# GpSimd's angle reduction and weight rounding reordered, two token updates moved to ScalarE, value products placed around the norm

### What does this kernel compute?

```python
x = x + xattn0(layernorm(x), ctx)            # scores = (ctx Wq^T+bq)(ctx Wk^T+bk)^T, softmax, mixes the tokens
x = x + ffn0(layernorm(x))                   # every token: (gelu(h W1 + b1) W2 + b2) * sigmoid(h . rw + rb); the residual is h = layernorm(x)
#   (ffn0 adds onto its own normed input, and the outer x is added as well)
x = x + xattn1(layernorm(x), ctx, pos, pos)  # 32 heads of 16; k, v = ctx Wkv; q, k rotated by cos/sin of pos * freqs
x = x + ternary_linear(layernorm(x))         # weight rounded to {-1, 0, 1} * scale, plus bias
```

### Which lines change?

GpSimd takes the first two steps of the angle reduction before the first half of Wkv, and rounds the second half (values) right after the first norm's roots, ahead of the last angle steps. The shift of the raw tokens (xn) and the residual's scale and shift (x) go from GpSimd to ScalarE as activations with a bias (and scale); GpSimd now makes the negated shift with one three-operand operation. On TensorE the order around the norm goes from KP2, X2T0, VP0, VP1, X2T1 to VP0, X2T0, VP1, X2T1, KP2. ScalarE's and VectorE's programs are reordered to match: the gelu of each pair, the rounding of weight chunks, the key rotations and the rests of the hidden values are interleaved otherwise.

```diff
@@ -111,7 +111,7 @@
     order += [("KP", 0, 0), ("KP", 1, 1)]
     order += [("AT", k, 2 + k) for k in range(CT)]
     order += [("XM", 0, 6), ("XM", 1, 7)]
-    order += [("KP", 2, 6), ("X2T", 0, 2), ("VP", 0, 0), ("VP", 1, 1), ("X2T", 1, 4), ("VP", 2, 3), ("KP", 3, 7), ("VP", 3, 5)]
+    order += [("VP", 0, 0), ("X2T", 0, 2), ("VP", 1, 1), ("X2T", 1, 4), ("KP", 2, 6), ("VP", 2, 3), ("KP", 3, 7), ("VP", 3, 5)]
     order += [("F1", p, p % 4) for p in range(PAIRS_F)]
     order += [("F2", i, 5 - i) for i in range(T)]
     order += [("KT", n, 6 + n % 2) for n in range(2 * QUADS)]
@@ -478,13 +478,13 @@
             for k in range(1, CT):
                 mixing(1, k, (0, 1, 2))
 
-            keys_values("KP", 0, 2)
-            transpose_tokens("X2T", 1, 0)
             pe.wait_ge(wkv_hi, 2)
             pe.wait_ge(wkv_lo, 2)
             keys_values("VP", 1, 0)
+            transpose_tokens("X2T", 1, 0)
             keys_values("VP", 1, 1)
             transpose_tokens("X2T", 1, 1)
+            keys_values("KP", 0, 2)
 
             def hidden(p):
 
@@ -754,6 +754,9 @@
 
             for k in range(CT):
                 act.activation(atth[:, k, :], group(act, "AT", k), ACT.Copy).then_inc(at_hi, 1)
+            for i in range(T):
+                act.wait_ge(ln_shift, i + 1)
+                act.activation(xn[:, i, :], x[:, i, :], ACT.Identity, bias=shift[:, 0, i:i + 1]).then_inc(x_mid, 1)
             for i in range(2):
                 key_copy(i)
             act.wait_ge(angles, 14)
@@ -763,12 +766,16 @@
                 last = act.activation(dst[:, :, :, 1], a_, ACT.Sin)
                 last.then_inc(tables, 1)
             w1_round(1)
-            key_copy(2)
             round_tokens("X2T", 0, x2h, x2_hi)
             value_copy(0)
+            round_tokens("X2T", 1, x2h, x2_hi)
             act.activation(warm[:, 2:3], warm[:, 0:1], ACT.Gelu_apprx_tanh)
             value_copy(1)
-            round_tokens("X2T", 1, x2h, x2_hi)
+            key_copy(2)
+            for i in range(T):
+                act.wait_ge(ln_shift, T + i + 1)
+                act.wait_ge(ln_xn, i + 1)
+                act.activation(x[:, i, :], x[:, i, :], ACT.Identity, scale=gain[:, i:i + 1], bias=shift[:, 1, i:i + 1]).then_inc(x_res, 1)
 
             def gelu_pair(p):
                 c = p // 2
@@ -783,10 +790,6 @@
                     last = act.activation(g[:, c % 2, f % FPC, :], src[:, j * N:(j + 1) * N], ACT.Gelu_apprx_tanh, bias=b1[:, f:f + 1])
                 last.then_inc(emptied("F1", p), 1)
 
-            def gelu(c):
-                gelu_pair(2 * c)
-                gelu_pair(2 * c + 1)
-
             def key_stack(q):
                 for n in (2 * q, 2 * q + 1):
                     act.activation(kst[:, n, :], group(act, "KT", n), ACT.Copy).then_inc(emptied("KT", n), 1)
@@ -800,21 +803,22 @@
                 act.activation(sv[:, :, :, 1, :], src, ACT.Copy)
                 act.activation(sv[:, :, :, 0, :], src, ACT.Copy).then_inc(kst_hi, 1)
 
+            gelu_pair(0)
+            w1_round(2)
             value_copy(2)
-            gelu_pair(0)
             act.wait_ge(z_done, T)
             act.wait_ge(rb_half, 1)
             act.activation(ez[:], zr[:], ACT.Tanh, scale=0.5, bias=half_rb[:, 0:1]).then_inc(z_tanh, 1)
+            gelu_pair(1)
             key_copy(3)
-            gelu_pair(1)
+            w2_round(0)
+            gelu_pair(2)
             value_copy(3)
-            w2_round(0)
-            w1_round(2)
-            gelu(1)
+            w2_round(1)
+            gelu_pair(3)
             act.wait_ge(const_set, 1)
             key_round(0)
             key_round(1)
-            w2_round(1)
             w1_round(3)
             gelu_pair(4)
             key_stack(0)
@@ -988,12 +992,11 @@
                 dve.tensor_tensor(z, z, cosd[:, i].rearrange("p f e -> p (f e)").unsqueeze(1).to_broadcast([P, H, HD]),
                                   ALU.mult).then_inc(k_cos, 1)
 
-            w1_rest(0, slice(0, 1), False)
+            w1_rest(0, slice(0, 2), False)
             xm_add(0)
             ln_moments(1, 0)
-            w1_rest(0, slice(1, 2), False)
+            xm_add(1)
             ln_apply(1, 0)
-            xm_add(1)
             ln_moments(1, 1)
             w1_rest(0, slice(2, 3), False)
             ln_apply(1, 1)
@@ -1001,28 +1004,28 @@
             w1_rest(0, slice(3, 4))
             rest_tokens("X2T", 1, x2l, x2h, x2_hi)
 
+            def split_hidden(p):
+                wait_read(dve, "F1", p)
+                c, f = p // 2, slice(2 * p % FPC, 2 * p % FPC + 2)
+                dve.tensor_tensor(gl[:, c % 2, f, :], g[:, c % 2, f, :], f32(gh[:, c % 2, f, :]), ALU.subtract).then_inc(g_lo, 1)
+
             w1_rest(1)
             dve.wait_ge(ld["rw"], 16)
             for i in range(T):
                 dve.tensor_tensor_reduce(qn[:, i, :], xn[:, i, :], rw[:], 1.0, 0.0, ALU.mult, ALU.add, zr[:, i:i + 1]).then_inc(z_done, 1)
             rotate_keys(0)
+            split_hidden(0)
             rotate_keys(1)
+            split_hidden(1)
             dve.wait_ge(z_tanh, 1)
             dve.tensor_scalar(router[:], ez[:], 0.5, 0.5, ALU.mult, ALU.add).then_inc(router_done, 1)
-
-            def split_hidden(c):
-                for p in (2 * c, 2 * c + 1):
-                    wait_read(dve, "F1", p)
-                    f = slice(2 * p % FPC, 2 * p % FPC + 2)
-                    dve.tensor_tensor(gl[:, c % 2, f, :], g[:, c % 2, f, :], f32(gh[:, c % 2, f, :]), ALU.subtract).then_inc(g_lo, 1)
-
-            split_hidden(0)
+            rotate_keys(2)
+            rotate_keys(3)
             w2_rest(0)
             w1_rest(2)
-            rotate_keys(2)
-            split_hidden(1)
-            rotate_keys(3)
+            split_hidden(2)
             w2_rest(1)
+            split_hidden(3)
             w1_rest(3)
             w2_rest(2)
             dve.wait_ge(router_done, 1)
@@ -1030,13 +1033,15 @@
             for i in range(T):
                 dve.wait_ge(x_res, i + 1)
                 dve.scalar_tensor_tensor(x[:, i, :], b2[:], router[:, i:i + 1], x[:, i, :], ALU.mult, ALU.add).then_inc(x_b2, 1)
-            split_hidden(2)
+            split_hidden(4)
+            split_hidden(5)
 
             group(dve, "F1", 5)
             dve.memset(f32(qst[:].rearrange("p r a h n -> p (r a h n)")), 0.0).then_inc(qst_zero, 1)
             w1_rest(CHUNK_Q)
             w2_rest(3)
-            split_hidden(3)
+            split_hidden(6)
+            split_hidden(7)
             def ff_add(i):
 
                 dve.wait_ge(x_b2, i + 1)
@@ -1171,28 +1176,36 @@
                 pool.wait_ge(wkv_hi, half + 1)
                 pool.tensor_tensor(wkvl[:, :, c], wkv[:, :, c], f32(wkvh[:, :, c]), ALU.subtract).then_inc(wkv_lo, 1)
 
+            def reduce_angles(n, c):
+                pool.wait_ge(angles, 4 + 2 * n)
+                pool.tensor_scalar(turns[:, 1, :], turns[:, 0, :], c, 0.0, ALU.mult, ALU.add).then_inc(angles, 1)
+                pool.wait_ge(angles, 5 + 2 * n)
+                pool.tensor_tensor(both, both, turns[:, 1, :], ALU.subtract).then_inc(angles, 1)
+
+            def mean_shift(n, i):
+                pool.wait_ge(ln_rstd, T * n + i + 1)
+                pool.tensor_scalar(shift[:, n, i:i + 1], mv[:, n, i, 0:1], rstd[:, n, i:i + 1], -1.0, ALU.mult, ALU.mult).then_inc(ln_shift, 1)
+
+            reduce_angles(0, c1)
+            reduce_angles(1, c2)
             split_weights(0, "wk")
             pool.wait_ge(ld_w1[0], 16)
             pool.tensor_scalar(w1h[0][:], w1r[0][:], 1.0, 0.0, ALU.mult, ALU.add).then_inc(w1_his, 1)
             for i in range(T):
                 inverse_root(0, i)
             for i in range(T):
-                pool.wait_ge(ln_rstd, i + 1)
-                pool.tensor_tensor(shift[:, 0, i:i + 1], mv[:, 0, i, 0:1], rstd[:, 0, i:i + 1], ALU.mult).then_inc(ln_shift, 1)
-            for i in range(T):
-                pool.wait_ge(ln_shift, i + 1)
-                pool.tensor_scalar(xn[:, i, :], x[:, i, :], shift[:, 0, i:i + 1], 0.0, ALU.subtract, ALU.add).then_inc(x_mid, 1)
-            for n, c in enumerate((c1, c2, c3)):
-                pool.wait_ge(angles, 4 + 2 * n)
-                pool.tensor_scalar(turns[:, 1, :], turns[:, 0, :], c, 0.0, ALU.mult, ALU.add).then_inc(angles, 1)
-                pool.wait_ge(angles, 5 + 2 * n)
-                pool.tensor_tensor(both, both, turns[:, 1, :], ALU.subtract).then_inc(angles, 1)
+                mean_shift(0, i)
+            split_weights(1, "wv")
+            reduce_angles(2, c3)
             for n, (edge, op) in enumerate(((3.1415925, ALU.min), (-3.1415925, ALU.max))):
                 pool.wait_ge(angles, 10 + 2 * n)
                 pool.tensor_scalar(both, both, edge, 0.0, op, ALU.add).then_inc(angles, 2)
-            split_weights(1, "wv")
             for i in range(T):
                 inverse_root(1, i)
+            for i in range(T):
+                pool.wait_ge(ln_rstd, T + i + 1)
```

(13 more changed lines are left out.)

### Where does the old version spend its time?

The page is one execution under the profiler, slowest core; times in us unless marked ns, Lnnn a source line. Parts: engine busy times, 40 slices in busy tenths (PEclk is TensorE's granted clock), DMA queues, the critical chain, the costliest instruction groups (busy, mean ns, idle before and its releaser), DMA issues.

```text
span 187.1 us, 3876 instructions; the slowest of 8 cores (181.6 to 187.1 us)
## 1 busy us (share of the span) xinstructions
PE 168.3 (90%) x1389; PEld 139.4 (75%) x1389; DVE 130.6 (70%) x247; ACT 118.0 (63%) x244; POOL 83.8 (45%) x176
## 2 busy tenths in 40 slices
PE   7989891989995996799998999899999999999974
PEld 6666680769994895589885776788888888887763
DVE  0589770839529909589833297988998988958772
ACT  3256536253559069999847156998998998786120
POOL 3359989101770350151501287888678650100330
PEclk9999999589998799999999999999999999999999
DMA  5999906950516050005003230000000000000002
GB/s 124 221 263 341 346 16 187 273 214 2 172 56 224 0 226 0 0 18 210 4 0 112 112 112 1 4 1 7 1 5 1 8 1 5 4 3 4 0 25 87
DMA packets 4210, 15.85 MB, mean 85 GB/s; under 512 B 480, under 2 KB 1248, under 8 KB 2784
## 3 DMA queue, kind: packets, MB, share of 16 engines
q1 hardware_dynamic: 3904, 15.27, 25.2%
q10 hardware_dynamic: 288, 0.34, 0.6%
HBM read 15.02 MB, written 0.52 MB: 83 GB/s over the span
## 4 chain that ended last, share of the span: by engine, by line
PE 56%; ACT 13%; DVE 9%; POOL 9%; DMA 7%; issue 3%; SPq 1%; DVEq 0%; ACTq 0%; POOLq 0%
PE banks L392 24%; PE banks L623 8%; PE banks L647 8%; PE banks L662 7%; DMA w1r<-in_w 7%; ACT w2h L748 3%; POOL xn L1184 2%; PE banks L532 2%; ACT kst L792 1%; DVE gl L1017 1%; PE banks L693 1%; POOL wkvl L1172 1%; DVE w1l L960 1%; ACT w2h L868 1%; POOL rstd L1140 1%
## 5 line engine op out<-in xcount | busy, mean ns | idle before, releaser
L1072 DVE TENSOR_REDUCE nmx<-banks 128x1 f32<-128x512 f32 x64 | 40.8, 682 | 5.1 <-PE banks L623 5.1
L874 ACT ACTIVATE wt<-banks 128x512 f32<-128x512 f32 x64 | 34.8, 596 | 6.8 <-PE banks L647 6.1
L623 PE MATMUL banks<-kst,qst 128*128 128x512 f32 x64 | 27.7, 438 | 0.0
L647 PE MATMUL banks<-qst,kst 128*128 128x256 f32 x128 | 25.6, 288 | 0.5 <-ACT wt L874 0.5
L647 PEld LDWEIGHTS banks<-qst,kst 128*128 128x128 f32 x128 | 21.5, 188 | 3.7 <-ACT wt L874 1.2
L392 PE MATMUL banks<-x2h,w1h 128*128 128x256 f32 x64 | 17.2, 285 | 0.9 <-ACT x2h L730 0.9
L662 PE MATMUL banks<-wt,va 128*17 128x128 f32 x512 | 17.1, 274 | 0.0
L392 PE MATMUL banks<-x2l,w1h 128*128 128x256 f32 x64 | 16.9, 280 | 0.0
L392 PE MATMUL banks<-x2h,w1l 128*128 128x256 f32 x64 | 16.9, 280 | 0.0
L1205 POOL TENSOR_TENSOR kstg<-kr,kstg 128x256 fp32r<-128x256 f32 x8 | 8.1, 1017 | 18.8 <-ACT kstg L801 18.8
L966 DVE TENSOR_TENSOR w2l<-w2r,w2h 128x2048 fp32r<-128x2048 f32 x4 | 9.2, 2292 | 10.4 <-ACT w2h L748 10.4
(11 more groups left out here) (185 smaller groups left out, 422.6 us busy)
## 6 DMA issues: line engine op xcount, KB each, us to landing
w1r<-in_w SPq DMA_DIRECT2D x4, 1024.0 KB, 15.0
w2r<-in_w SPq DMA_DIRECT2D x4, 1024.0 KB, 8.8
wkv<-in_wkv SPq DMA_DIRECT2D x2, 512.0 KB, 12.1
w1r<-in_l_wq SPq DMA_DIRECT2D x1, 1024.0 KB, 4.7
w2r<-in_l_wout SPq DMA_DIRECT2D x1, 1024.0 KB, 4.8
w2r<-in_l_wt SPq DMA_DIRECT2D x1, 1024.0 KB, 4.7
ct<-in_ctx SPq DMA_DIRECT2D x2, 256.0 KB, 5.8
x<-in_x SPq DMA_DIRECT2D x1, 512.0 KB, 7.9
```

Of the source, the lines that this page charges most:

```text
L623: pe.matmul(wait_bank(pe, "M", (u, n)), qst[:, u % RING, n // 2, n % 2, :], kst[:, 2 * q + n // 2, :], start=True, stop=True).then_inc(fil ...
L647: mm = pe.matmul(bank[b][:, pr * 2 * P:(pr + 1) * 2 * P], kst[:, 2 * q + pr, cols(n)], qst[:, u % RING, pr].rearrange("p h n -> p (h n)"), ...
L874: act.activation(wt[:, number % WT_RING, :], bank[SCORE_BANK[number]], ACT.Exp, scale=float(HD) ** -0.5).then_inc(exp_done, 1)
L1072: dve.tensor_reduce(nmx[:, u, n:n + 1], group(dve, "M", (u, n)), AX.X, ALU.max, negate=True).then_inc(emptied("M", (u, n)), 1)
```

### What were the times without the change?

| | |
|---|---|
| time, median of 3 | 188.21 us (187.42 to 188.39) |
| the profiled execution's own time | 188.88 us |
| its span, slowest core (core 2) | 187.1 us (others 181.6 to 186.3) |
| TensorE matmul busy | 168.3 us (90%) |
| VectorE busy | 130.6 us (70%) |
| ScalarE busy | 118.0 us (63%) |
| GpSimd busy | 83.8 us (45%) |
| chain that ended last | PE 56%, ACT 13%, DVE 9%, POOL 9%, DMA 7% |
| mean granted TensorE clock, core 2 | 0.973 |

### What was predicted before the run?

TensorE, 90% busy, was taken to bound the kernel. Norm 7.6 us, first W2 rest up to 3.7 us and key stacks 2.7 us gave a 14.0 us ceiling; less 3 us, 188.2 - 11.0 = 177.2 us, range 173.8 to 181.8 us.

### What happened to the run time?

Faster: a run takes 6.6% less time than it did.

The kernel after takes 175.88 us (median of 4 runs, 175.54 to 176.19), the kernel before on the same chip 188.3 us: a ratio of 0.934, 95% interval 0.9292 to 0.9388. It is 12.4 us faster; the forecast was 177.2 us in a range of 173.8 to 181.8 us.

A forecast was written before the change was run, and what follows sets the result against it.

The forecast's parts named there:

- GpSimd's queue ahead of the root: Second norm: with 4.17 us of raw shifts off GpSimd, the root follows the variance at once; TensorE's 4.31 us wait is covered.
- 7.6 us for the norm: Second norm to hidden products: 4.3 us wait, 2.4 us slow clock and 0.9 us for rounded tokens saved; start 33.1, not 40.7 us.
- The low clock behind two waits: TensorE runs slow behind the normed-token wait (2.4 us lost) and behind the first W2 rest wait (1.6 us).
- the wait for the first W2 rest: Feed-forward stage: TensorE waits 2.1 us, then runs 1.6 us slow; earlier rounding on ScalarE saves up to 3.7 us.
- Taking 3 us off, as ScalarE would become the limit: Feed-forward stage: ScalarE gains two activation pairs, 1.2 us each, with about TensorE's work left, so some waits return; 3 us deducted.
- waits for key stacks: TensorE's 2.7 us of waits, with ScalarE nearly full from 65 to 93 us, counted as savable since rotated keys come earlier.
- The attention simply starts earlier: Attention after the feed-forward stage: it should simply start earlier, with no gain or loss of its own counted.
- The strongest way to a slower kernel: ScalarE's sines, token updates and rounding delay the gelus; small TensorE waits and low clock exceed the gain, near 190 us; slower: 0.02.

### Why was the prediction right, and where its sum was off?

The main cause of the measured 12.4 us is that two delays ahead of TensorE went, each worth about half, and they add up: with the changes around the norm alone the kernel took 0.9652 of the time of before, with those of the feed-forward stage alone 0.9663, with both 0.934. The first is GpSimd's late inverse root of the second norm, the second ScalarE's late fifth gelu.

**GpSimd's queue ahead of the root: right.** The prediction said that the root waits for GpSimd's shifts, clamps and value weights and would follow the variance at once. It did: 28.21 us behind a variance written at 28.12 us, where before it started at 31.95 us for one written at 27.43 us. With the shift of the raw tokens alone put back on GpSimd (3.99 us of work) the root started at 30.86 us, and the hidden products came 2.9 us later behind the first mixing product; the kernel took 0.947 of the time of before instead of 0.934. The order of TensorE's products is hardly a cause: with the old order put back the kernel took 176.38 us against 175.88 us, within the intervals.

**7.6 us for the norm: mechanism right, size 0.4 us off.** The prediction added up a wait of 4.3 us, 2.4 us of low clock and 0.9 us for the rounded tokens. From the first mixing product to the hidden products it took 18.92 us before (21.78 to 40.70) and 11.71 us after (22.45 to 34.16), 7.2 us less; the wait for the second tile (0.57 us) was not in the sum. The slowest core began the mixing 0.7 us later, so 6.5 us are left in absolute time. The prediction read one core. On another core of the same execution GpSimd rounded the first W1 chunk, which stands ahead of the norm's work in its queue, from 12.73 us on instead of 16.35 us, the wait was 1.25 us long with no low clock behind it, and the hidden products started at 34.81 us. Over the eight cores the wait grows as this rounding moves towards the mixing: 1.25 us where it starts 8.4 us ahead of it, 1.9 us at 7.8 to 8.1 us, 3.7 us at 6.1 us, 4.3 us at 5.4 us. From mixing to hidden products the cores took 13.7 to 18.9 us before and 11.7 us after, all eight of them. So the first half of the gain is the gain of the cores whose weights land late, and the cores' spread fell from 5.5 to 1.9 us.

**The low clock behind two waits: right for the first; the second cost nothing where the prediction put it.** The prediction had a lower clock behind the wait for the normed tokens and another behind the wait for the first W2 rest. With 20 matmuls put into the first wait, the value products ran at 0.23 us each instead of 0.43 us, so the low clock (0.60 granted on average from 33.1 to 40.7 us, between its levels of 1.2 and 2.4 GHz) comes from the 4.3 us in which TensorE did nothing. The Trainium skill, "TensorE: Matmul & The Clock Gate", What's actually happening, says that throttled is the default state and activity releases it; the trace agrees. On a core where these matmuls ended with the wait, the way from mixing to hidden products took 16.8 us instead of 18.9 us, so this low clock cost 2.1 us, where the prediction had 2.4 us. The whole kernel was 1.2 us faster, as the added matmuls outlasted the wait on other cores. The 1.6 us of low clock behind the wait for the first W2 rest, though, cost nothing in the kernel before: its core with a clock of 0.998 took 146.8 us from its hidden products to the end, the one with the low clock 146.4 us. The time that the first saved was waited away for the key stacks, 1.8 us where the other waited 0.2 us. With only ScalarE's old order put back, the rotated keys come early and nothing hides it: four cores had a low clock behind that wait and took 143.0 to 143.2 us from the hidden products to the end, the others 141.4 to 141.6 us, 1.6 us less.

**Taking 3 us off, as ScalarE would become the limit: the step that failed.** Behind the hidden products the prediction had a 2.1 us wait for the first W2 rest, 1.6 us of low clock and 2.7 us of waits for key stacks, 6.4 us, and kept 3.4 us. Measured were 6.2 us (146.4 to 140.2 us). The forecast of 177.2 us lies no further off the measured 175.88 us because errors offset each other: the 0.4 us too much for the norm and the mixing's start 0.7 us later made up for part of the 3 us. ScalarE's work was taken to be about as long as TensorE's; in the kernel after, from 34.16 to 77 us, it is busy for 37.4 us and TensorE for 41.9 us, and the two new pairs of activations took 1.35 and 1.52 us. What made ScalarE late in the kernel before was waiting: 6.36 us for rotated keys, which VectorE made only behind the first W2 and the third W1 rest, then 3.6 us of rounding W2 and W1 (68.24 to 71.85 us) with the fifth gelu's products ready at 68.5 us. In the kernel after it waits 4.37 us for TensorE at that gelu and has slack. The end follows that one operation: 115.2 to 115.6 us after it on every core compared, in ten kernels. Both orders are needed; with only VectorE's late rotations put back 2.2 us were lost from the hidden products to the end, with only ScalarE's order put back 1.2 us, or 2.8 us on the cores whose clock fell, and with both orders and the residual put back 6.2 us. Moving the residual off GpSimd is a small part: with it alone put back the kernel took 176.62 us, and each core 0.8 us more from the hidden products to the end. That was with the residual as multiply and add, 2.36 us; the 4.13 us that it took in the kernel before were not tried in the new order.

**The attention simply starts earlier: right.** From the fifth gelu to the end nothing changed. The strongest way to a slower kernel, gelus held up by sines, updates and rounding in ScalarE's queue, did not come: the first gelu started 3.2 us behind the first hidden product in the kernel after, 4.9 us in the kernel before.

### What carries over to other kernels?

When an engine off the critical path makes a small value that the critical one waits for, look at what stands ahead of it in its queue, on every core: late data on one core turns queue length into waiting time there. Then find the one operation from which the end is a constant distance (here the fifth gelu), and price each change by how much it moves that operation. The same 1.6 us of low clock cost nothing where a wait behind it shrank by as much, and cost 1.6 us where no such wait followed. A busy share near 1 in a stage does not say that the engine limits it, if it entered the stage late after a wait.

### What did the runs show of the hardware that was not expected?

GpSimd's scale-and-shift of a 128x512 tile took 2.1 us with multiply and subtract in the kernel before, and 0.75 us with multiply and add in the kernel that has the changes around the norm alone, both with VectorE mostly idle. The two rows hold two tiles each, the kernel before first:

```profile
51.03 4.13 POOL L1271 TENSOR_SCALAR x<-x,gain,shift 128x512 f32<-128x512 f32 x2
```

```profile
43.60 1.51 POOL L1278 TENSOR_SCALAR x<-x,gain,shift 128x512 f32<-128x512 f32 x2
```

The raw shift took 2.1 us a tile as subtract and add in the kernel before and 2.0 us as add and add when it was put back on GpSimd in the kernel after, so it is not the subtraction alone; the cause was not tried. Whether the other form would have brought part of the gain without moving the operations was not tried either.

GpSimd and VectorE hold each other up in turn. In the kernel after, the last key addition took 3.27 us beside a W2 rest, where the other three took 1.29 to 1.68 us, and the W1 rest behind it took 3.38 us, where others took 2.28 us. VectorE's rows first, then GpSimd's:

```profile
48.03 2.28 DVE L970 TENSOR_TENSOR w2l<-w2r,w2h 128x2048 fp32r<-128x2048 f32 x1
50.23 3.38 DVE L964 TENSOR_TENSOR w1l<-w1r,w1h 128x2048 fp32r<-128x2048 f32 x1
```

```profile
48.19 3.27 POOL L1212 TENSOR_TENSOR kr<-kr,rbuf 128x512 f32<-128x512 f32 x1 [1.09 <-DVE kr L992]
```

The addition ends 1.15 us after the W2 rest does (50.31 to 51.46 us), and the W1 rest ends 2.15 us after the addition, as if each waited for the other's whole instruction. The Trainium skill, "SBUF — State Buffer", SBUF: two separate sides, calls the pair of ports that they share "an exclusive lock, not a bandwidth split", for VectorE operations with two SBUF inputs too, beside a GpSimd operation that reads SBUF; the trace agrees.
